# A projection stage fed by half items through two half buffers, one weight transposed in a later stage, and first loads cut smaller

**Profiler page.** The page is one execution under the profiler, slowest core; times in us unless marked ns, Lnnn a source line. Parts: engine busy times, 40 slices in busy tenths (PEclk is TensorE's granted clock), DMA queues, the critical chain, the costliest instruction groups (busy, mean ns, idle before and its releaser), DMA issues.

```text
span 1636.5 us, 21429 instructions
## 1 busy us (share of the span) xinstructions
PE 1581.6 (97%) x6912; PEld 1303.7 (80%) x6912; DVE 1034.8 (63%) x1423; ACT 456.6 (28%) x763; POOL 17.9 (1%) x37
## 2 busy tenths in 40 slices
PE   6898899999999979999999999999999999999998
PEld 5687688888888768888888888888888888888886
DVE  5463567777777754467436754575445767776776
ACT  4222233222222332235322532244223211111111
POOL 0000000000000000000000000000000000000000
PEclk9899999999999989999999999999999999999999
DMA  9879763333332675757594658566555544545452
GB/s 175 184 189 239 163 160 109 110 103 112 116 114 98 154 184 160 179 154 198 146 202 133 174 145 199 146 174 179 159 172 158 162 170 171 176 160 170 167 179 97
DMA packets 188888, 259.33 MB, mean 158 GB/s; under 512 B 15040, under 2 KB 113344, under 8 KB 188608
## 3 DMA queue, kind: packets, MB, share of 16 engines
q1 hardware_dynamic: 188864, 259.06, 57.3%
HBM read 168.82 MB, written 88.08 MB: 157 GB/s over the span
## 4 chain that ended last, share of the span: by engine, by line
issue 99%; POOLq 0%; POOL 0%; DVE 0%; DVEq 0%
POOL rstd L556 0%; POOLq L554 0%; DVE region_f L1219 0%; POOLq L556 0%; DVEq L50 0%; POOL minus_half L552 0%; POOLq L1418 0%
## 5 line engine op out<-in xcount | busy, mean ns | idle before, releaser
L1245 PE MATMUL bank<-region_t,region_l 128*128 128x512 f32 x3072 | 704.9, 390 | 5.5 <-DVE region_l L247 3.3
L1245 PEld LDWEIGHTS bank<-region_t,region_l 128*128 128x128 f32 x3072 | 576.9, 188 | 129.1 <-issue 9.5
L1245 PE MATMUL bank<-region_n,region_l 128*128 128x512 f32 x1536 | 354.8, 390 | 6.0 <-DVE region_l L247 6.0
L1245 PEld LDWEIGHTS bank<-region_n,region_l 128*128 128x128 f32 x1536 | 289.2, 188 | 66.5 <-DVE region_l L247 6.4
L1245 PE MATMUL bank<-region_t,region_n 128*128 128x512 f32 x960 | 226.3, 399 | 33.0 <-DVE region_t L247 25.8
L1245 PEld LDWEIGHTS bank<-region_t,region_n 128*128 128x128 f32 x960 | 185.4, 194 | 73.5 <-DVE region_t L247 14.3
L693 ACT CAST region_l<-bank 128x512 fp32r<-128x512 f32 x128 | 75.1, 586 | 337.0 <-DVE bank L1032 336.8
L212 DVE STREAM_TRANSPOSE region_f<-region_f 128x512 f32<-128x512 f32 (+3 forms) x85 | 121.0, 1426 | 69.9 <-DMA region_f<-in_x 42.9
L1032 DVE STREAM_TRANSPOSE bank<-region_f 128x512 f32<-128x512 f32 x128 | 88.8, 716 | 120.3 <-DMA region_f<-prob_scratch 118.1
L1286 PE MATMUL bank<-region_t,region_l 128*128 128x512 f32 x576 | 135.7, 389 | 0.0
L247 DVE TENSOR_TENSOR region_t<-region_f,region_t 128x1024 fp32r<-128x1024 f32 (+2 forms) x70 | 102.2, 1491 | 41.8 <-ACT region_t L568 34.4
(11 more groups left out here) (57 smaller groups left out, 830.7 us busy)
## 6 DMA issues: line engine op xcount, KB each, us to landing
region_f<-in_x SPq DMA_DIRECT2D x64, 512.0 KB, 4.5
region_f<-in_ctx SPq DMA_DIRECT2D x128, 256.0 KB, 5.5
prob_scratch<-prob SPq DMA_DIRECT2D x128, 256.0 KB, 2.7
region_f<-prob_scratch SPq DMA_DIRECT2D x128, 256.0 KB, 4.3
region_f<-in_x SPq DMA_DIRECT2D x128, 128.0 KB, 2.7
region_f<-zx_scratch SPq DMA_DIRECT2D x32, 512.0 KB, 3.6
out<-region_f SPq DMA_DIRECT2D x31, 512.0 KB, 2.8
q_scratch<-prob SPq DMA_DIRECT2D x8, 1024.0 KB, 9.9
```

The source lines that it names most:

```text
L1245: mm = nc.tensor.matmul(dst, lhs(a), rhs(b), start=first and n == 0, stop=last and n == len(PASSES) - 1)
```

**Timings so far.**

| what | value |
|---|---|
| time before, median of 3 runs | 1637.91 us (1637.56 to 1638.33) |
| profiled execution: its own time | 1638.24 us |
| profiled execution: span | 1636.5 us |
| TensorE matmuls, busy | 1581.6 us (97%) |
| VectorE busy | 1034.8 us (63%) |
| ScalarE busy | 456.6 us (28%) |
| first matmul starts | 14.32 us |
| first matmul of the second stage starts | 259.19 us |

**Computes.**

```python
# x (4, 1024, 1024), memory (4, 2048, 512), W_mem (1024, 512), W_gate (1024, 2048), all float32
memory_proj = einsum('bme,de->bmd', memory, W_mem)
scores = einsum('bnd,bmd->bnm', x, memory_proj) / sqrt(1024)
attn = softmax(scores, axis=-1)
memory_context = einsum('bnm,bmd->bnd', attn, memory_proj)
gate = sigmoid(einsum('bnf,df->bnd', concatenate([x, memory_context], -1), W_gate) + b_gate)
fused = x + gate * memory_context
out = fused * rsqrt(mean(fused ** 2, -1) + 1e-6) * norm_w
```

**Patch.** The items become halves of 1 MB that go through two half buffers in turn: a half is loaded when the half before the last has been transposed. W_gate1 (E0 and E1) goes through in four such halves at other places in the order, and each half of E0 is stored by itself. W_mem is no longer transposed in the first stage and stored: it is loaded again in the last batch of attention, transposed there on VectorE in one instruction between two units, and split from the transposed tile; the loads of the four tiles of the other weight move from the first units of that batch to its fourth and fifth. The first loads of W_mem and G0 come in a quarter, a quarter and a half, where they came in two halves. The diff, cut to its core:

```diff
+        f_wraw, f_wt = F[:, 4 * KW:20 * KW], F[:, 20 * KW:36 * KW]
...
-        ITEMS = ("G0", "G1", "X0", "E0", "X1", "X2", "E2", "X3", "X4", "E1", "X5", "X6", "X7")
-        BLOCKS = tuple(name for name in ITEMS if name[0] != "E")
+
+        HALVES = ("G1a", "G1b", "X0a", "X0b", "E0a", "X1a", "X1b", "E0b", "X2a", "X2b", "E1a", "X3a", "X3b", "E1b",
+                  "X4a", "X4b", "X5a", "X5b", "X6a", "X6b", "X7a", "X7b")
+        BLOCKS = ("G0", "G1", "X0", "X1", "X2", "X3", "X4", "X5", "X6", "X7")
         NBLOCKS = len(BLOCKS)
         LAST = NBLOCKS - 1
         def nth(name):
-            return ITEMS.index(name) + 1
+            return HALVES.index(name) + 1
...
+        LEAD = ((0, 2), (2, 4), (4, 8))
+
+        def lead_of(t):
+
+            return t // 2 if t < HT else 2
+
+        def w_piece(lead, n):
+
+            lo, hi = LEAD[lead]
+            src = a_wf.rearrange("p t (q c j) -> p t c q j", q=NQ, j=SQ)
+            if lead == 2:
+                ts, c = slice(lo, hi), n
+                return (src[:, ts, c], *(a_w[:, part, ts, P * c:P * (c + 1)].rearrange("p t (q j) -> p t q j", q=NQ)
+                                         for part in (HI, LO)))
+            t, cs = lo + n // 2, range(2 * (n % 2), 2 * (n % 2) + 2)
+            return (src[:, t, cs[0]:cs[1] + 1],
+                    *(a_w[:, part, t, P * cs[0]:P * (cs[1] + 1)].rearrange("p (c q j) -> p c q j", q=NQ, j=SQ)
                       for part in (HI, LO)))
+
+        def w_count(t, c):
+
+            return 2 * t + c // 2 + 1 if t < HT else 2 * HT + c + 1
...
-            for h in range(2):
+            for h, (lo, hi) in enumerate(LEAD):
                 for q in range(NQ):
-                    sp.dma_start(a_wf[SQ * q:SQ * (q + 1), DT // 2 * h:DT // 2 * (h + 1)],
-                                 w_mem[CHX * q + CHX // 2 * h:CHX * q + CHX // 2 * (h + 1), :].rearrange(
+                    sp.dma_start(a_wf[SQ * q:SQ * (q + 1), lo:hi],
+                                 w_mem[CHX * q + SQ * lo:CHX * q + SQ * hi, :].rearrange(
                                      "(t j) c -> j t c", j=SQ)).then_inc(w_loaded[h], 16)
-                load_quadrants(sp, a_in, w_gate[0:BANK, D:2 * D], D, g0_loaded[h], part=(h, 2))
-
-            def load_item(name):
-                sp.wait_ge(item_t, nth(name) - 1)
-                k = int(name[1])
+                load_quadrants(sp, a_in, w_gate[0:BANK, D:2 * D], D, g0_loaded[h],
+                               part=(lo // (hi - lo), DT // (hi - lo)))
+
+            def load_half(name):
+                n, k, h = nth(name) - 1, int(name[1]), "ab".index(name[2])
+                if n < 2:
+                    sp.wait_ge(g0_tile_t, HT * (n + 1))
+                else:
+                    sp.wait_ge(half_t, n - 1)
                 if name[0] == "X":
-                    load_quadrants(sp, a_in, x_rows[BANK * k:BANK * (k + 1), :], D, item_loaded)
-                elif name == "E2":
-                    load_quadrants(sp, a_in, w_mem, C, item_loaded)
+                    src = x_rows[BANK * k:BANK * (k + 1), :]
                 else:
-                    load_quadrants(sp, a_in, w_gate[BANK * k:BANK * (k + 1), 0:D], D, item_loaded)
+                    src = w_gate[BANK * k:BANK * (k + 1), D * "EG".index(name[0]):D * "EG".index(name[0]) + D]
+                v = a_in.rearrange("p (b s f) -> p b s f", s=2, f=CHX // 2)[:, :, n % 2]
+                for q in range(NQ):
+                    lo = CHX * q + CHX // 2 * h
+                    sp.dma_start(v[SQ * q:SQ * (q + 1)],
+                                 src[:, lo:lo + CHX // 2].rearrange("(b i) f -> i b f", i=SQ)
+                                 ).then_inc(half_loaded[n % 2], 16)
+
+            def store_raw(k):
+                sp.wait_ge(half_t, nth(("E0a", "E0b")[k]))
+                sp.dma_start(raw_b[:, k].bitcast(F32), (ef_x, ef_y)[k]).then_inc(raw_stored[k], 16)
...
-            g1 = w_gate[BANK:2 * BANK, D:2 * D]
-            sp.wait_ge(g0_tile_t, HT)
-            load_quadrants(sp, a_in, g1, D, g1_half_loaded, part=(0, 2))
-            sp.wait_ge(item_t, 1)
-            load_quadrants(sp, a_in, g1, D, item_loaded, part=(1, 2))
-            load_item("X0")
-            load_item("E0")
+            for name in ("G1a", "G1b", "X0a", "X0b", "E0a"):
+                load_half(name)
             store_wc(0)
-            load_item("X1")
-            sp.wait_ge(item_t, nth("E0"))
-            sp.dma_start(raw_b.bitcast(F32).rearrange("p k n -> p (k n)"), a_ef).then_inc(raw_stored, 16)
+            load_half("X1a")
+            store_raw(0)
+            load_half("X1b")
+            load_half("E0b")
             store_wc(1)
-            load_item("X2")
+            load_half("X2a")
+            store_raw(1)
+            load_half("X2b")
+            load_half("E1a")
             store_q(0)
-            load_item("E2")
-            load_item("X3")
+            load_half("X3a")
+            load_half("X3b")
+            load_half("E1b")
             store_q(1)
-            sp.wait_ge(item_t, nth("E2"))
-            sp.dma_start(wm_dram, a_ef.rearrange("p (t n) -> p t n", t=CT)).then_inc(wm_stored, 16)
-            load_item("X4")
-            store_q(2)
-            load_item("E1")
-            load_item("X5")
-            store_q(3)
-            load_item("X6")
-            store_q(4)
-            load_item("X7")
+            load_half("X4a")
+            load_half("X4b")
+            for k in range(5, 8):
+                load_half(f"X{k}a")
+                store_q(k - 3)
+                load_half(f"X{k}b")
             store_q(5)
...
-            sp.wait_ge(wm_stored, 16)
-            for u in range(1, 6):
+            load_quadrants(sp, f_wraw, w_mem, C, wraw_loaded)
+            with sp.Fori(1, 4) as u:
                 step_sp(LB + u)
-                for t in (2 * u - 2, 2 * u - 1):
-                    if t < 2 * CT:
-                        sp.dma_start(f_wcm[t], (wc_dram if t < CT else wm_dram)[:, t % CT]).then_inc(wcm_loaded[t], 16)
+            sp.wait_ge(wm_t, 1)
+            for u in range(4, 6):
+                for t in (2 * u - 8, 2 * u - 7):
+                    sp.dma_start(f_wcm[t], wc_dram[:, t]).then_inc(wcm_loaded[t], 16)
+                step_sp(LB + u)
...
             for k in range(LAST):
-                if k == 0:
-                    act.wait_ge(g1_half_t, 1)
-                else:
-                    act.wait_ge(item_t, nth(BLOCKS[k + 1]))
+                following = BLOCKS[k + 1]
+                act.wait_ge(half_t, nth(following + "a"))
                 act.wait_ge(q_half, k + 1)
                 split_half(0)
                 for c in range(CT):
                     evacuate(k, c)
-                if k == 0:
-                    act.wait_ge(item_t, 2)
+                act.wait_ge(half_t, nth(following + "b"))
                 split_half(1)
-                if BLOCKS[k + 1] == "X0":
-                    act.wait_ge(item_t, nth("E0"))
+                if following == "X0":
+                    act.wait_ge(half_t, nth("E0a"))
                     w7_split(A11, ef_x)
+                if following == "X1":
+                    act.wait_ge(half_t, nth("E0b"))
                     w7_split(A12, ef_y)
-                if BLOCKS[k + 1] == "X4":
-                    act.wait_ge(item_t, nth("E1"))
+                if following == "X3":
+                    act.wait_ge(half_t, nth("E1b"))
                     w7_split(S4, ef_y)
-                if BLOCKS[k + 1] == "X5":
+                if following == "X5":
...
-            def transpose_item(name, dst=a_tf, tiles=DT):
-                dve.wait_ge(item_loaded, (nth(name) - 1) * (16 * NQ))
-                transpose_blocks(dst, a_in, tiles).then_inc(item_t, 1)
+            def transpose_half(name, dst=a_tf):
+                n, h = nth(name) - 1, "ab".index(name[2])
+                dve.wait_ge(half_loaded[n % 2], (n // 2 + 1) * (16 * NQ))
+                nc.vector.transpose(
+                    dst.rearrange("p (t b i) -> p t b i", t=DT, i=SQ)[:, HT * h:HT * (h + 1)],
+                    a_in.rearrange("p (b t j) -> p t b j", t=DT, j=SQ)[:, HT * (n % 2):HT * (n % 2 + 1)]
+                    ).then_inc(half_t, 1)
...
+            dve.wait_ge(xt_ready, 1)
+            transpose_half("G1a")
+            split_half(3, 0)
             for k in range(LAST):
                 following = BLOCKS[k + 1]
-                if k == 0:
-                    dve.wait_ge(xt_ready, 1)
-                    dve.wait_ge(g1_half_loaded, 16 * NQ)
-                    transpose_blocks(a_tf, a_in, DT, part=(0, 2)).then_inc(g1_half_t, 1)
-                    split_half(3, 0)
-                    dve.wait_ge(xt_ready, 2)
-                    dve.wait_ge(item_loaded, 16 * NQ)
-                    transpose_blocks(a_tf, a_in, DT, part=(1, 2)).then_inc(item_t, 1)
-                else:
-                    dve.wait_ge(xt_ready, 2 * (k + 1))
-                    transpose_item(following)
```

(80 more changed lines are left out.)

**Forecast.** The prediction took TensorE to bound the kernel where the change acts. It summed 1637.9 - 20 (gaps) - 1 (start) + 1 (late load and transpose) = 1618 us, 8 in 10 between 1610 and 1629.

**After the run.** New time over old: 0.9852, so faster.

| | before | after |
|---|---|---|
| time, median of 4 runs each | 1638.12 us (1637.56 to 1639.06) | 1613.71 us (1612.07 to 1614.04) |
| ratio, 95% interval | | 0.9852 (0.9839 to 0.9865) |
| profiled execution: own time beside span | 1638.24, 1636.5 us | 1613.78, 1612.0 us |
| first matmul | 14.32 us | 9.46 us |
| first matmul of the second stage | 259.19 us | 231.32 us |

What follows compares the result with a forecast made beforehand.

Steps and rivals of the forecast that it cites:

- The gaps and their lower clock cost 26 us: First stage, three disturbed stretches of TensorE: lose 10.0, 7.8 and 8.2 us, 26 us in all, gaps and lower clock together.
- Some 20 of them come back, and one short gap may remain: First stage: some 20 of the 26 us return; the stage stays near what the queue can carry.
- Small stores stuck behind big items make one of the gaps: First stage: eviction of the second block waited 11.9 us for the store of the first, costing TensorE 7.2 us.
- W_mem leaves the stage, which relieves the queue: First stage: the 2 MB load and 2 MB store of the transposed W_mem go; no size of its own.
- The start in quarters is worth 1 us: Start, where the first matmul waits 14.3 us: the same 4 MB must land, so a gain of 1 us.
- The late load and transpose cost at most 1 us: Last batch: an added 2 MB load and 4.45 us transpose cost at most 1 us; VectorE busy 14.4 us of 20.
- What the stage gains reaches the end: Behind the first stage: everything is bound by TensorE, so the gain should reach the end; no loss set down.
- The rival: shorter rows halve the queue's rate: First stage: loads outgrow a block's 21.3 us, ten blocks lose 33 us in place of 26, about 1645 us; slower 0.04.

**Why the prediction held, and where its steps were off.**

The main cause: loading and transposing now overlap, so the DMA engines hardly pause and TensorE no longer runs out of operands between the blocks. In the kernel before an item of 2 MB was loaded, transposed and only then followed by the next load; a turn took 16 to 18 us against 21.3 us of work in a block (96 matmuls at 90 in 20 us), and each of the three extra items (the two halves of W_gate1, and W_mem) took a turn for which no block gave work. With two half buffers the DMA engines moved 220 GB/s instead of 196 between 24 and 140 us, TensorE did 510 matmuls there instead of 447, and all three gaps (7.2, 5.5 and 5.9 us) were gone. With the overlap alone taken out of the kernel after (each half loaded only when the one before it is transposed) the kernel took 1661.4 us, 1.0123 of the time of the kernel before, where the kernel after takes 0.985 of it: some 45 us more. This run also pays the turns of the smaller units (9.5 us for 1 MB), so the 45 us are not the worth of the change. That the overlap suffices without the late transpose is shown by the half buffers with W_mem still transposed in the first stage: ratio 0.9824 to the kernel before, and no gap. Two buffers for whole items in the old order were not run, so what the new order of the items adds is not measured.

That the forecast came out 4.4 us from the measured gain (20 us against 24.4) is in part luck, since its errors cancel: the gaps gave 5.0 us more than was forecast and the start 1.9 us more, the late transpose took nothing of the 1 us set down for it, and behind the stage 3.4 us were lost for which the forecast had no term.

Step by step:

- *The gaps and their lower clock cost 26 us.* Right: 25.0 us came back in the stage.
- *Some 20 of them come back, and one short gap may remain.* The term was mis-sized: all came back. The guess that the queue would be too full for the last of it failed, though the DMA engines show a busy share of 1.02 from 24 to 140 us. With 4 MB more in the queue, and 235 GB/s, the gaps stayed away too.
- *Small stores stuck behind big items make one of the gaps.* This step failed as a cause. With the first store issued ahead of the extra item, and nothing else changed, the time was the same (ratio 0.9995), and the gap moved one block on, from 7.2 us before X0 to 7.9 us before X1. The wait that ends last names the place where the lack of lead (of operands that are ready before TensorE asks for them) shows, not what used the lead up.
- *W_mem leaves the stage, which relieves the queue.* In the kernel before, that alone removes one gap of three and brings 8 to 13 us; with half buffers it brings nothing that can be seen: the kernel that transposes W_mem early has the ratio 0.9824 (0.9808 to 0.9840), the kernel after beside it 0.9849 (0.9833 to 0.9865). The parts do not add up, because either one fills the same gap.
- *The start in quarters is worth 1 us.* Undersized for the stage, and open for the end: the first matmul came 4.9 us earlier and 2.9 us of it were left at 60 us; with the first loads in halves again the second stage started 2.8 us later, but the kernel kept its ratio (0.985), within some 3 us.
- *The late load and transpose cost at most 1 us.* Right: from the first wait of the last batch to the end of the span the traces with W_mem transposed late take 497.3 to 497.8 us, those with W_mem transposed early 497.2 to 497.9 us. But the window that was read for it (1300 to 1320 us) lies in the gate stage and not in the last batch. In the last batch VectorE has more room: windows of the kernel after (length, busy us and instructions of TensorE, its weight loads, VectorE, ScalarE and GpSimd, then granted clock, DMA share, GB/s), around the 4.45 us transpose at 1159.6 us,

```profile
1140.00:1160.00 20.00, 20.00 (x90) 16.53 (x90) 9.87 (x19) 5.64 (x13) 0.00 (x0) 1.00 0.44 128
1160.00:1180.00 20.00, 20.00 (x90) 16.57 (x89) 12.52 (x17) 5.64 (x13) 0.00 (x0) 1.00 0.44 133
1180.00:1200.00 20.00, 20.00 (x90) 16.57 (x89) 9.52 (x18) 5.65 (x13) 0.00 (x0) 1.00 0.58 173
```

  VectorE goes from 9.9 to 12.5 us busy in 20, and TensorE does its 90 matmuls throughout.
- *What the stage gains reaches the end.* Nearly: 24.5 of 27.9 us. In these two traces 1.2 us are lost by the start of attention (26.7 us are left there), and about 3 us in short waits in attention, at the changes of batch and three units behind them (5.2 us after, 1.9 us before), in code that the change doesn't touch. The 1.2 us do not belong to the change: in a second trace of the kernel after 28.2 us were gained in the stage and 29.0 us were left at the start of attention. The short waits came to 2.9 to 6.4 us in the other traces; whether they belong to the change is open.
- *The rival: shorter rows halve the queue's rate.* It did not happen: the mean rose to 220 GB/s with rows of 512 B. That mean also holds stores and idle time; in stretches of loads alone the kernel before moved 220 GB/s with rows of 1 KB (56 to 62 us) and the kernel after 213 to 215 with rows of 512 B (30 to 36, 62 to 66 and 84 to 90 us), some 3% less. The 33 us that this rival lets the blocks lose come from no row. Even the quarters, where the rows of G0 are 256 B, paid little: from the first transpose of the first quarter (7.3 us) to that of the second (12.8 us) 1 MB landed in 5.5 us; the second half of the kernel before, 2 MB, took 9.6 us (12.2 to 21.8 us). The Trainium skill, page "DMA: Bandwidth & Descriptors", section Specifications, asks for at least 512 B in a transfer for the full rate. The trace agrees for the halves (213 to 215 GB/s); for 256 B it shows a loss of 0.7 us (5.5 against 4.8) in a MB of which half had such rows, in which the smaller transfers may have a part.

**What to carry to other kernels.**

Where a stage feeds the bounding engine through one buffer, time a turn of it (from one consumer instruction to the next) and compare it with the work that a turn brings: an extra item in the sequence is free only as long as its turn fits into the lead that the others have built up. When a gap is explained by a transfer stuck behind another, move that transfer alone before believing it; here the gap only moved. Two remedies for the same gap don't add up, so once loading and transposing overlap, ask again whether the second one (here the late transpose) is still worth its code.

**What the runs showed of the hardware.**

Halving a transfer did not halve its turn: 2 MB took 16 to 18 us from transpose to transpose in the kernel before, 1 MB took 9.5 us where each half was loaded only after the transpose of the one before it. The transposes themselves halve (4.45 and 2.31 us); from the end of one to the start of the next, the load and the stores that share its queue took 11.5 to 13.8 us for 2 MB and 7.0 to 7.4 us for 1 MB. Halves without overlap were therefore worse here than whole items.

A pause costs clock in some places and not in others. Windows of the kernel after (columns as above):

```profile
20.00:30.00 10.00, 8.70 (x38) 6.86 (x37) 7.78 (x10) 2.63 (x5) 0.00 (x0) 1.00 0.98 181
...
530.00:535.00 5.00, 4.87 (x14) 3.88 (x15) 5.00 (x5) 1.84 (x3) 0.00 (x0) 0.66 0.78 159
```

Behind the pause of 1.3 us at 23 us the granted clock stayed at 1.00; behind one of 2.2 us before 530 us the mean of 5 us was 0.66, so a part of them ran at the lower of the two levels (1.2 in place of 2.4 GHz), and the twelve matmuls there took 4.60 us. In the kernel before a pause of 2.6 us at the same point of the program was followed by twelve in 3.00 us, and in a second trace of the kernel after a pause of 1.8 us was too. TensorE's timeline at this point, in the kernel after, in its second trace and in the kernel before:

```profile
530.13 4.60 PE L1324 MATMUL bank<-region_n,region_l 128*128 128x512 f32 x12 [2.17 <-DVE region_f L925]
...
529.44 3.00 PE L1324 MATMUL bank<-region_n,region_l 128*128 128x512 f32 x12 [1.78 <-DVE region_f L925]
...
558.44 3.00 PE L1286 MATMUL bank<-region_n,region_l 128*128 128x512 f32 x12 [2.61 <-DVE region_f L891]
```

The 1.6 us, less the 0.4 us by which the pause was shorter than in the kernel before, are the 1.2 us that were lost between the first stage and attention in that trace. A pause of some 2 us is thus not priced by its length alone: the longer one, of 2.6 us, was the cheaper.
